# A perceiver block with eight experts: the gate and up weights of experts 4 to 6 split into fp16 halves, and attention's similarities ahead of its table entries

## The chip, the cores and the metric

The kernel runs on the 8 cores of one Trainium2 chip. Every core works on one of 8 batch items with its own copy of all the weights; the cores don't exchange anything. The metric is the device time in microseconds of the slowest core, from one launch.

## The reference

Each batch item has 64 tokens of width 256 and a context of 1601 rows of width 256. Three sublayers follow one another, each added to its input after a layer norm:

```
x = x + xattn(layernorm(x), ctx)       # 3 rounds: softmax over slots, weighted mean of ctx, GRU cell
x = x + attn(layernorm(x))             # 16 heads of 64, with a position term looked up in a table
x = x + ffn(layernorm(x))              # 8 experts, the 2 best of each token

# attn, for each head
sim = q @ k.T * scale
pos = min(reversed cumulative sum of sigmoid(sim), 63)
E   = q @ pos_emb                      # the table of entries, one per integer position
sim = sim + interpolate(E, pos)
out = softmax(sim) @ v

# ffn, for expert e
gate, up = split(x @ gate_up_w[e])     # 256 -> 2 x 512
out_e = (silu(gate) * up) @ down_w[e]  # 512 -> 256
y = sum over the 2 best experts of share_e * out_e
```

All inputs are fp32.

## The kernel before, in words

The program is written engine by engine. Each engine runs its own list in the order written out by hand, and semaphores order the lists against one another. So an engine that waits holds back all that stands behind the wait in its list.

**Attention.** `project` makes queries and keys in fp16 passes, `sims(g)` makes, for a half g of the heads, the similarities (PSUM bank 4 + g, `SIM`) and the table entries (bank 6 + g, `EP`) in fp32, a matmul of the one kind beside one of the other kind in the other half of the array's rows and columns. ScalarE turns `SIM` into half gates (`half_gates`, L577) and copies `EP` twice (`both_tables`, L580 and L581). VectorE builds the running sums of the gates and from them, bit by bit, picks entries (`shift_pick`, L1417), ScalarE following with copies (`move`). TensorE meanwhile runs `idle` matmuls on zeros (L663, 128x512 fp16), then two matmuls that make the fractional part (L918, L919, bank `REST`), more `idle` ones, and then adds the picked entry and its two neighbours to `SIM` (`into_scores`, L925). VectorE takes the largest (L1443), softmax follows, and `merge_heads` (L972) makes the output projection with `wo`.

**Between attention and the experts.** VectorE adds the residual (L1471, `x2`), a layer norm goes through VectorE, TensorE, GpSimd (L353), VectorE (L1069, `xn`), TensorE (transpose, L672) and ScalarE (`x3T`, L629). TensorE makes the router's logits (L1027), VectorE finds the two best experts in a chain of some ten small instructions from L1478 on.

**Experts.** Each expert's gate and up weights (1 MB, `gu_of(e)`) and down weights (0.5 MB, `dn_of(e)`) are loaded by SP's queue in the order of the experts, from the moment that the last GRU step is done; both loads count on `in_ex[e]`, which stands at 32 when both have landed. On TensorE `up(e)` (L1000) makes 4 fp32 matmuls with 512 columns into one of three PSUM banks: two halves c of the contraction, two halves h of the outputs, where h picks the upper or the lower 64 rows of the output. ScalarE makes the tanh of the gate (L640), VectorE makes `sg` (L1491) and `hid` (L1508), `turn_hidden` transposes two experts' hidden rows (L1009), ScalarE copies them (L633), and `down(e)` (L1019) adds to one accumulator. TensorE's order is up 0, 1, 2, turn 0, then for each e: up(e + 3), down(e), with a turn behind down 1 and 3 and 4 and 5. `up(e)` waits until `hid` of expert e - 3 is done, since it takes that bank.

Of the kernel before, what the change touches and what calls it, by code (L numbers as in the profile page):

```python
# [19 lines left out]
ALU = mybir.AluOpType  # L20
# [7 lines left out]
WS = 64.0  # L28
# [11 lines left out]
def perceiver_program(nc, d, shapes):  # L40
# [15 lines left out]
    with ExitStack() as ctx:  # L56
# [110 lines left out]
        def gu_of(e):  # L167
            return gu_early[:, e] if e < LATE else gu_late[e - LATE]

        def dn_of(e):  # L170
            return dn_early[:, e] if e < LATE else dn_late[e - LATE]
# [32 lines left out]

        x3T = over(C * N)
        lg8 = over(E)
        eq = over(E)
# [25 lines left out]
            h_turned x1b_done x_split_hi x_split_lo xT32_done q_proj k_proj v_proj q_taken k_taken v_taken  # L233
            sim_full gate_tanh gate_made pads_made tab_made moved picked up_done down_part cope_added
            logit_done p_exp p_done aT_full aT_done
            o_full y_full x3T_done logits_full e2_in e2_out
            even_cast rest_made up_full th_done sg_done hid_done hT_full hT_done down_done y_done mask_made step""".split()
        S = {n: sem(n) for n in names}
# [7 lines left out]
         h_turned, x1b_done, x_split_hi, x_split_lo, xT32_done, q_proj, k_proj, v_proj, q_taken, k_taken,  # L246
         v_taken, sim_full, gate_tanh, gate_made, pads_made, tab_made, moved, picked, up_done, down_part, cope_added,
         logit_done, p_exp, p_done, aT_full,
         aT_done, o_full, y_full, x3T_done, logits_full, e2_in, e2_out,
         even_cast, rest_made, up_full, th_done, sg_done, hid_done, hT_full, hT_done, down_done, y_done, mask_made, step) = (S[n] for n in names)  # L250

# [180 lines left out]
        def _(act):  # L432
# [145 lines left out]

            def both_tables(g):
                act.activation(tab[:, 0, hv[g], 0:N], EP[g], ACT.Copy)  # L580
                act.activation(tab[:, 1, hv[g], 0:N], EP[g], ACT.Copy).then_inc(tab_made, 1)  # L581

            half_gates(0)
            both_tables(0)
            half_gates(1)
            act.wait_ge(gate_tanh, 2)
            act.activation(gate[:, hv[1]], gate[:, hv[1]], ACT.Copy, bias=-0.5, scale=0.5).then_inc(gate_made, 1)
            both_tables(1)

# [35 lines left out]
            take_heads(1)  # L625


            act.wait_ge(ln_turned, 3)
            act.activation(x3T, T, ACT.Copy).then_inc(x3T_done, 1)  # L629
            def take_hidden(k):  # L630
                act.wait_ge(hT_full, k + 1)
                e0, many = turns[k][0] % 4, len(turns[k])
                act.activation(hidT[:, e0:e0 + many].rearrange("p k c n -> p (k c n)"), HT[k % 2][:, 0:many * C * P],  # L633
                               ACT.Copy).then_inc(hT_done, 1)

            for e in range(E):
                act.wait_ge(up_full, e + 1)
                if e > 1:
                    act.wait_ge(sg_done, e - 1)
                act.activation(th[:, e % 2], UP[e % UPS][:, 0:FH], ACT.Tanh, scale=0.5).then_inc(th_done, 1)  # L640
                if e == 0:
                    act.wait_ge(e2_in, 1)
                    act.activation(top[:, 3:4], top[:, 2:3], ACT.Exp).then_inc(e2_out, 1)
                if e in (2, 4, 6):
                    take_hidden(e // 2 - 1)
            take_hidden(3)
            take_hidden(4)


        @block.tensor  # L650
        def _(pe):
# [227 lines left out]
            def project(w, out, g, done):  # L879
# [3 lines left out]
                last.then_inc(done, 1)  # L883

            def sims(g):

                pe.wait_ge(q_taken, g + 1)
                pe.wait_ge(k_taken, g + 1)
                for r0 in range(2):
                    for i in range(HT4):  # L890
                        t = g * HT4 + i
                        for out, r, mov in ((SIM[g], r0, kT[:, t]), (EP[g], 1 - r0, pos_tab[:])):
                            rows = slice(r * DH, (r + 1) * DH)
                            last = pe.matmul(out[rows, i], qT[rows, t], mov[rows], start=(i == 0), stop=(i == HT4 - 1))
                last.then_inc(sim_full, 1)
# [14 lines left out]

            sims(1)
            values(0)
            values(C - 1).then_inc(v_proj, 1)

            idle(3, 22)

# [3 lines left out]
            idle(3, 2)  # L920
            pe.wait_ge(picked, 8)
            idle(3, 3)

# [69 lines left out]
            def up(e):  # L993

                pe.wait_ge(in_ex[e], 32)
                if e >= UPS:
                    pe.wait_ge(hid_done, e - UPS + 1)
                for c in range(C):
                    for h in range(C):
                        last = pe.matmul(UP[e % UPS][h * N:(h + 1) * N], x3T[:, c * N:(c + 1) * N],  # L1000
                                         gu_of(e)[:, c, h].rearrange("p g n -> p (g n)"), start=(c == 0),
                                         stop=(c == C - 1))
                last.then_inc(up_full, 1)
# [40 lines left out]
        def _(dve):  # L1044
# [421 lines left out]
            for g in range(2):  # L1466
                dve.wait_ge(o_full, g + 1)
                dve.tensor_copy(oT[:, 1, 2 * g:2 * g + 2], O[g][1].rearrange("p (u n) -> p u n", n=N)).then_inc(heads_done[g], 1)
            dve.wait_ge(y_full, 1)
            dve.wait_ge(x1b_done, 1)  # L1470
# [106 lines left out]
```

## Time and profile before

| | us |
|---|---|
| median of 3 runs | 131.14 (122.14 to 131.32) |
| the profiled execution | 121.85 |
| its span on the slowest core (core 4) | 119.5 |
| spans of the other cores | 118.5 to 119.4 |
| TensorE busy | 107.7 (90%) |
| VectorE busy | 71.2 (60%) |
| ScalarE busy | 55.4 (46%) |
| GpSimd busy | 28.0 (23%) |
| HBM read | 20.97 MB |

The span is the time from a core's first to its last instruction; 2.35 us of the profiled execution's time lie around it. Each core's times are counted from its own first instruction. TensorE's share contains the idle matmuls on zeros (27.7 us busy in 103 instructions), so it doesn't say by itself where TensorE is the bound.

### The profile page before, as it was taken

How to read it: one execution, taken by the hardware profiler on the slowest of the kernel's cores; microseconds unless marked ns; L12 is line 12 of the kernel's file. 1: busy time of each engine (PE TensorE's matmuls, PEld its weight loads, DVE VectorE, ACT ScalarE, POOL GpSimd, SP SyncE). 2: the span in 40 equal slices, each digit the busy share in tenths (PEclk: the TensorE clock that was granted, in tenths of full speed). 3: DMA queues.
4: the chain of work that ended last, by engine and by line, in shares of the span. 5: the costliest groups of instructions: out<-in, count | busy, mean ns of one | idle time of the engine just before them, and what ended most of it. 6: DMA issues, size and time to landing. Idle time of an engine off the chain costs nothing.

```text
span 119.5 us, 3272 instructions; the slowest of 8 cores (118.5 to 119.5 us)
## 1 busy us (share of the span) xinstructions
PE 107.7 (90%) x1316; PEld 69.3 (58%) x1316; DVE 71.2 (60%) x248; ACT 55.4 (46%) x173; POOL 28.0 (23%) x36
## 2 busy tenths in 40 slices
PE   5978989988896998969989998999899999999992
PEld 2556857667496854957634953456373335555581
DVE  5289597895559646595473369995533673323210
ACT  4017999991379933699500271722410123131320
POOL 4052087996030291304901000000001000000000
PEclk9999999999999999999999999999999999999999
DMA  3999999997000000000029999999999995000000
GB/s 60 227 289 258 347 374 335 313 304 312 8 5 0 5 0 0 5 0 5 0 58 396 336 271 307 339 333 299 347 322 354 335 339 195 1 0 5 3 0 22
DMA packets 4925, 21.24 MB, mean 178 GB/s; under 512 B 941, under 2 KB 1455, under 8 KB 3503
## 3 DMA queue, kind: packets, MB, share of 16 engines
q1 hardware_dynamic: 4623, 20.77, 53.6%
q10 hardware_dynamic: 288, 0.27, 0.7%
q8 instruction: 10, 0.16, 0.6%
q14 instruction: 4, 0.03, 0.1%
HBM read 20.97 MB, written 0.07 MB: 176 GB/s over the span
## 4 chain that ended last, share of the span: by engine, by line
PE 40%; issue 27%; DVE 19%; ACT 7%; POOL 5%; POOLq 1%; DVEq 0%
PE bank L1000 12%; PE bank L656 6%; PE bank L1019 6%; PE bank L663 6%; PE bank L813 4%; ACT aqk L445 2%; PE bank L1009 2%; POOL arena L392 2%; DVE e L1149 2%; DVE mx L1155 1%; DVE e L1202 1%; ACT e L495 1%; POOL A L385 1%; DVE arena L1279 1%; PE bank L747 1%
## 5 line engine op out<-in xcount | busy, mean ns | idle before, releaser
L663 PE MATMUL bank<-idle 128*128 128x512 f16 x103 | 27.7, 402 | 2.1 <-DVE idle L1082 1.2
L663 PEld LDWEIGHTS bank<-idle 128*128 128x128 f16 x103 | 10.1, 106 | 13.7 <-issue 4.9
L813 PE MATMUL bank<-arena,e 128*64 128x129 f32 x156 | 9.9, 276 | 2.2 <-DVE e L1202 2.2
L495 ACT ACTIVATE e<-e,shift,rinv 128x64 f32<-128x64 f32 x27 | 11.5, 429 | 0.4 <-DVE shift L1162 0.4
L360 POOL TENSOR_TENSOR aqk<-aqk 128x1024 f16<-128x1024 f32 x4 | 8.4, 2132 | 11.6 <-ACT aqk L487 5.9
L813 PEld LDWEIGHTS bank<-arena,e 128*64 128x64 f32 x156 | 8.5, 135 | 3.5 <-DVE e L1202 3.2
L353 POOL TENSOR_TENSOR ln_r<-ln_var,minus_half 128x1 f32<-128x1 f32 x3 | 1.7, 566 | 35.0 <-DVE ln_var L1063 35.0
L640 ACT ACTIVATE arena<-bank 128x256 f32<-128x256 f32 x8 | 3.1, 384 | 12.7 <-PE bank L1000 12.7
L1491 DVE SCALAR_TENSOR_TENSOR arena<-arena,bank 128x256 f32<-128x256 f32 x8 | 3.4, 420 | 9.0 <-ACT arena L640 9.0
L656 PE MATMUL bank<-q,arena 128*128 128x64 f16 x234 | 8.0, 193 | 0.7 <-DVE arena L1279 0.6
L656 PEld LDWEIGHTS bank<-q,arena 128*128 128x128 f16 x234 | 7.4, 98 | 1.8 <-DVE arena L1279 1.2
L656 PE MATMUL bank<-h,arena 128*128 128x64 f16 x144 | 6.4, 193 | 1.2 <-DVE h L1269 0.9
L1000 PE MATMUL bank<-gu_early,arena 128*64 128x512 f32 x32 | 7.3, 597 | 0.0
L656 PEld LDWEIGHTS bank<-h,arena 128*128 128x128 f16 x144 | 5.5, 98 | 2.6 <-DVE h L1269 1.9
L704 PE MATMUL bank<-arena 128*128 128x512 f32 (+1 forms) x16 | 5.6, 491 | 0.0
L495 ACT ACTIVATION_READ_ACCUMULATOR e<-e,shift,rinv 128x1 f32 x27 | 5.1, 189 | 0.0
L1019 PEld LDWEIGHTS bank<-dn_early,arena 128*64 128x64 f32 x64 | 3.8, 137 | 2.3 <-issue 2.3
L1279 DVE TENSOR_TENSOR arena<-bank,arena 128x512 f16<-128x512 f32 (+1 forms) x7 | 4.4, 646 | 1.2 <-ACT arena L440 1.2
L1508 DVE SCALAR_TENSOR_TENSOR arena<-arena,bank 128x256 f32<-128x256 f32 x8 | 3.8, 481 | 1.6 <-PE bank L1009 1.4
L1202 DVE TENSOR_TENSOR e<-e,rw 128x256 f32<-128x256 f32 (+2 forms) x12 | 4.5, 375 | 0.4
L633 ACT ACTIVATE arena<-bank 128x512 f32<-128x512 f32 (+1 forms) x5 | 2.6, 512 | 4.2 <-PE bank L1009 4.2
L445 ACT ACTIVATE aqk<-arena 128x256 f16<-128x256 f32 x11 | 4.4, 409 | 0.0
(203 smaller groups left out, 214.4 us busy)
## 6 DMA issues: line engine op xcount, KB each, us to landing
gu_early<-in_gu SPq DMA_DIRECT2D x4, 1024.0 KB, 11.6
aqk<-in_aqk SPq DMA_DIRECT2D x1, 2048.0 KB, 19.5
dn_early<-in_dn SPq DMA_DIRECT2D x4, 512.0 KB, 13.6
aqk<-in_gu SPq DMA_DIRECT2D x2, 1024.0 KB, 24.0
arena<-in_gu SPq DMA_DIRECT2D x2, 1024.0 KB, 26.1
arena<-in_ctx_main SPq DMA_DIRECT2D x3, 516.0 KB, 7.8
av<-in_av SPq DMA_DIRECT2D x1, 1024.0 KB, 21.4
wo<-in_wo SPq DMA_DIRECT2D x1, 1024.0 KB, 20.2
```

Of the source, the lines that this page charges most:

```text
L360: pool.tensor_tensor(aqk16[:, w, 1, c], aqk32[:, w, c], aqk16[:, w, 0, c], ALU.subtract).then_inc(aw_lo, 1)
L445: ins = act.activation(junk[:, t].rearrange("p (c n) -> p c n", c=C), X[:, t, :, 0:P], ACT.Square, accum_out=ms[:, t:t + 1])
L495: ins = act.activation(e32[:, t], e32[:, t], ACT.Exp, scale=rinv[:, t:t + 1], bias=shift[:, t:t + 1], accum_out=sm[:, t:t + 1])
L656: ins = pe.matmul(out, stat(a, c), mov(b, c), start=(first and i == 0), stop=(last and i == len(todo) - 1))
L663: pe.matmul(bank[:, b, :], idle16[:, 0:P], idle16[:], start=True, stop=True)
L704: last = pe.matmul(FOLD[e][part], wv[:, o, e * P:(e + 1) * P], wihT[:, o, g0:g1], start=(o == 0), stop=(o == C - 1))
L813: last = pe.matmul(U[c * N:(c + 1) * N], e32[:, t], X[:, t, c], start=(t == 0), stop=(t == MT - 1))
L1000: last = pe.matmul(UP[e % UPS][h * N:(h + 1) * N], x3T[:, c * N:(c + 1) * N], gu_of(e)[:, c, h].rearrange("p g n -> p (g n)"), start=(c == 0),
L1019: last = pe.matmul(OUT[c * N:(c + 1) * N], hidT[:, e % 4, j, h * N:(h + 1) * N], dn_of(e)[:, f, c], start=(e == 0 and f == 0), stop=(e == ...
L1202: dve.tensor_tensor(e32[:, t0:t1], e32[:, t0:t1], bc(rw[:, t0:t1]), ALU.mult).then_inc(a_done, 1)
L1279: dve.tensor_tensor(XT16[:, 1, :, t0 * P:t1 * P], XTP[g], XT16[:, 0, :, t0 * P:t1 * P], ALU.subtract).then_inc(XT_lo, 1)
L1508: dve.scalar_tensor_tensor(hid[:, k], sg[:, k], share[:, e:e + 1], UP[e % UPS][:, FH:2 * FH], ALU.mult, ALU.mult).then_inc(hid_done, 1)
```

## The change

Two things are changed.

Experts 4, 5 and 6 (`HALVED`) get their gate and up weights in two fp16 halves. ScalarE makes the high half, 64 times the weight rounded to fp16 (`high_up`, four pieces of 128x512 for an expert), VectorE makes the low half, what is left (`low_up`, four pieces). `x3T` is split in the same way into `x3T16`. `up(e)` then makes three passes in fp16 (high by high, low by high, high by low), 12 matmuls in place of 4. The halves of expert 4 go where the value weights `av` were, those of expert 5 where `wo` was, those of expert 6 where expert 0's weights were. The pieces are put between the work that ScalarE and VectorE have. The tanh's scale and the shares of the three experts take the factor 64 back.

In attention TensorE makes the similarities of both halves of the heads first, then the entries of both; a separate semaphore (`ep_full`) tells ScalarE of the entries, which it copies behind both halves' gates. Of the idle matmuls three of 22 are gone, and further on a wait for the eighth pick with the three idle matmuls behind it.

```diff
@@ table entries after similarities (ScalarE)
             def both_tables(g):
+                act.wait_ge(ep_full, g + 1)
                 ...
             half_gates(0)
-            both_tables(0)
             half_gates(1)
             act.wait_ge(gate_tanh, 2)
             act.activation(gate[:, hv[1]], ..., bias=-0.5, scale=0.5).then_inc(gate_made, 1)
+            both_tables(0)
             both_tables(1)
@@ ScalarE, behind attention's last copies
             take_heads(1)
+            def high_up(e, c, h):
+                act.wait_ge(in_ex[e], 32)
+                act.activation(gu16_of(e)[:, 0, c, h], gu_of(e)[:, c, h].rearrange("p g n -> p (g n)"), ACT.Copy,
+                               scale=WS).then_inc(ex_hi, 1)
+            for c in range(C):
+                for h in range(C):
+                    high_up(LATE, c, h)
             act.wait_ge(ln_turned, 3)
             act.activation(x3T, T, ACT.Copy).then_inc(x3T_done, 1)
+            act.wait_ge(x3T_done, 1)
+            act.activation(x3T16[:, 0], x3T, ACT.Copy).then_inc(x3_hi, 1)
+            act.wait_ge(y_full, 1)
+            for c in range(C):
+                high_up(LATE + 1, 0, c)
...
+                if e == 0:
+                    for h in range(C):
+                        high_up(LATE + 1, 1, h)
+                elif e in (1, 2):
+                    for h in range(C):
+                        high_up(LATE + 2, e - 1, h)
@@ TensorE, attention
+            def head_products(g, out, mov_of):
+                for i in range(HT4):
+                    t = g * HT4 + i
+                    for r in range(2):
+                        rows = slice(r * DH, (r + 1) * DH)
+                        last = pe.matmul(out[rows, i], qT[rows, t], mov_of(t)[rows], start=(i == 0),
+                                         stop=(i == HT4 - 1))
+                return last
...
-            pe.wait_ge(in_pos, 16)
             sims(0)
+            sims(1)
+            entries(0)
             pe.wait_ge(xT32_done, 1)
             pe.wait_ge(in_av, 16)
-            sims(1)
+            entries(1)
             values(0)
             values(C - 1).then_inc(v_proj, 1)
-            idle(3, 22)
+            idle(3, 19)
             ...
             idle(3, 2)
-            pe.wait_ge(picked, 8)
-            idle(3, 3)
@@ TensorE, up(e)
+                if e in HALVED:
+                    pe.wait_ge(x3_lo, 1)
+                    pe.wait_ge(ex_lo, C * C * (e - LATE + 1))
+                    for a, b in PASSES:
+                        for c in range(C):
+                            for h in range(C):
+                                last = pe.matmul(UP[e % UPS][h * N:(h + 1) * N], x3T16[:, a, c * N:(c + 1) * N],
+                                                 gu16_of(e)[:, b, c, h], ...)
@@ VectorE
+            def low_up(e, k):
+                c, h = divmod(k, C)
+                dve.wait_ge(ex_hi, C * C * (e - LATE) + k + 1)
+                dve.scalar_tensor_tensor(gu16_of(e)[:, 1, c, h], gu_of(e)[:, c, h]..., WS,
+                                         gu16_of(e)[:, 0, c, h], ALU.mult, ALU.subtract).then_inc(ex_lo, 1)
+            low_up(LATE, 0)
             dve.wait_ge(y_full, 1)
             dve.wait_ge(x1b_done, 1)
             link(dve.tensor_tensor(x2[:], x1b[:], Y, ALU.add))
             ...
             ln_normal(2, x2[:])
+            low_up(LATE, 1)
+            low_up(LATE, 2)
             dve.wait_ge(logits_full, 1)
...
+                if e == 0:
+                    link(dve.tensor_scalar(share[:, LATE:LATE + 3], share[:, LATE:LATE + 3], WS ** -2, None, ALU.mult))
+                    dve.wait_ge(x3_hi, 1)
+                    dve.tensor_tensor(x3T16[:, 1], x3T, x3T16[:, 0], ALU.subtract).then_inc(x3_lo, 1)
+                    low_up(LATE, 3)
+                elif e == 1:
+                    low_up(LATE + 1, 0)
+                    low_up(LATE + 1, 1)
+                elif e == 2:
+                    low_up(LATE + 1, 2)
+                    low_up(LATE + 1, 3)
+                    low_up(LATE + 2, 0)
+                elif e == 3:
+                    for piece in range(1, C * C):
+                        low_up(LATE + 2, piece)
```

## Rows read from the trace of the kernel before

**Rows 1.** The page: shares of the span, and granted clock and DMA share in 40 slices.

```profile
PE 107.7 (90%) x1316; PEld 69.3 (58%) x1316; DVE 71.2 (60%) x248; ACT 55.4 (46%) x173; POOL 28.0 (23%) x36
...
PEclk9999999999999999999999999999999999999999
DMA  3999999997000000000029999999999995000000
```

**Rows 2.** The chain that ended last, experts: start us, us, what.

```profile
93.17 5.20 PE bank L1000 x24
98.37 0.58 PE bank L1009 x4
...
100.82 0.87 PE bank L1019 x16
101.69 1.72 PE bank L1000 x8
```

**Rows 3.** Timeline of TensorE, attention's heads and scores: start us, us, engine line.

```profile
68.01 0.27 PE L894 MATMUL bank<-kT,arena 64*64 64x64 f32 x1
...
69.87 0.22 PE L894 MATMUL bank<-pos_tab,arena 64*64 64x64 f32 x1
69.88 0.22 PE L894 MATMUL bank<-kT,arena 64*64 64x64 f32 x1
...
77.32 1.02 PE L918 MATMUL bank<-arena,const 128*128 128x512 f32 x2
...
79.03 1.24 PE L663 MATMUL bank<-idle 128*128 128x512 f16 x5
80.11 2.75 PE L925 MATMUL bank<-arena,const 128*128 128x256 f32 x12
```

**Rows 4.** Timeline of VectorE, attention and the norm behind it.

```profile
69.73 0.29 DVE L1388 TENSOR_SCALAR arena<-arena 128x256 f32<-128x256 f32 x1 [1.19 <-ACT arena L577]
...
78.41 0.78 DVE L1417 COPY_PREDICATED arena<-arena 128x252 f32<-128x252 int16 x2 [0.20 <-ACT arena L594]
...
91.67 0.35 DVE L1069 TENSOR_SCALAR xn<-x,ln_md,ln_r 128x128 f32<-128x128 f32 x1 [0.68 <-POOL ln_r L353]
```

**Rows 5.** DMA answers of cores 0 and 7: expert 4's down weights, issue to landing.

```profile
66.79 0.71 SPq L328 DMA_DIRECT2D aqk<-in_dn  x1
aqk<-in_dn SPq DMA_DIRECT2D x1, 512.0 KB, 23.4
...
66.98 0.43 SPq L328 DMA_DIRECT2D aqk<-in_dn  x1
aqk<-in_dn SPq DMA_DIRECT2D x1, 512.0 KB, 22.4
```

**Rows 6.** VectorE's residual (x2) on cores 0 and 7; their spans.

```profile
88.88 0.29 DVE L1471 TENSOR_TENSOR x<-x1b,bank 128x128 f32<-128x128 f32 x1 [1.61 <-PE bank L972]
...
89.03 0.29 DVE L1471 TENSOR_TENSOR x<-x1b,bank 128x128 f32<-128x128 f32 x1 [1.61 <-PE bank L972]
...
core 0: 119.3 us, clock 1.000
...
core 7: 119.4 us, clock 1.000
```

**Rows 7.** Groups by line and shape, whole span: busy us, mean ns of one.

```profile
L456 ACT ACTIVATE arena<-arena 128x512 f16<-128x512 f32 x3 | 1.8, 622 | 0.0
...
L1279 DVE TENSOR_TENSOR arena<-bank,arena 128x512 f16<-128x512 f32 x6 | 4.0, 686 | 1.2 <-ACT arena L440 1.2
L1184 DVE SCALAR_TENSOR_TENSOR arena<-bank,iw_ws,arena 128x512 f16<-128x512 f32 x2 | 1.5, 743 | 0.0
```

**Rows 8.** Timeline of VectorE and TensorE, logits to the first turn.

```profile
93.22 0.17 DVE L1478 COPY arena<-bank 128x8 f32<-128x8 f32 x1 [1.20 <-PE bank L1027]
...
97.66 0.48 DVE L1508 SCALAR_TENSOR_TENSOR arena<-arena,bank 128x256 f32<-128x256 f32 x1
98.30 0.65 PE L1009 MATMUL bank<-const,arena 128*128 128x128 f32 x4
```

More of the change, by code:

```diff
@@ L168, in gu_of, with gu16_of @@
             return gu_early[:, e] if e < LATE else gu_late[e - LATE]
+        HALVED = (LATE, LATE + 1, LATE + 2)
+        halves_in = [t.bitcast(F16).rearrange("p (a c h n) -> p a c h n", a=2, c=C, h=C)
+                     for t in (av[:].rearrange("p c k n -> p (c k n)"), wo[:].rearrange("p t c n -> p (t c n)"),
+                               gu_early[:, 0].rearrange("p c h g n -> p (c h g n)"))]
+        def gu16_of(e):
+            return halves_in[e - LATE]
         def dn_of(e):
@@ L205, in perceiver_program @@
         x3T = over(C * N)
+        x3T16 = over(C * N, F16).rearrange("p (a n) -> p a n", a=2)
         lg8 = over(E)
@@ L233, in perceiver_program @@
             h_turned x1b_done x_split_hi x_split_lo xT32_done q_proj k_proj v_proj q_taken k_taken v_taken
-            sim_full gate_tanh gate_made pads_made tab_made moved picked up_done down_part cope_added
+            sim_full ep_full gate_tanh gate_made pads_made tab_made moved picked up_done down_part cope_added
             logit_done p_exp p_done aT_full aT_done
             o_full y_full x3T_done logits_full e2_in e2_out
-            even_cast rest_made up_full th_done sg_done hid_done hT_full hT_done down_done y_done mask_made step""".split()
+            even_cast rest_made ex_hi ex_lo x3_hi x3_lo up_full th_done sg_done hid_done hT_full hT_done down_done y_done mask_made step""".split()
         S = {n: sem(n) for n in names}
@@ L246, in perceiver_program @@
          h_turned, x1b_done, x_split_hi, x_split_lo, xT32_done, q_proj, k_proj, v_proj, q_taken, k_taken,
-         v_taken, sim_full, gate_tanh, gate_made, pads_made, tab_made, moved, picked, up_done, down_part, cope_added,
+         v_taken, sim_full, ep_full, gate_tanh, gate_made, pads_made, tab_made, moved, picked, up_done, down_part, cope_added,
          logit_done, p_exp, p_done, aT_full,
          aT_done, o_full, y_full, x3T_done, logits_full, e2_in, e2_out,
-         even_cast, rest_made, up_full, th_done, sg_done, hid_done, hT_full, hT_done, down_done, y_done, mask_made, step) = (S[n] for n in names)
+         even_cast, rest_made, ex_hi, ex_lo, x3_hi, x3_lo, up_full, th_done, sg_done, hid_done, hT_full, hT_done, down_done, y_done, mask_made, step) = (S[n] for n in names)
         heads_done = [sem(f"heads_done{g}") for g in range(2)]
@@ L639, in _ @@
                     act.wait_ge(sg_done, e - 1)
-                act.activation(th[:, e % 2], UP[e % UPS][:, 0:FH], ACT.Tanh, scale=0.5).then_inc(th_done, 1)
+                act.activation(th[:, e % 2], UP[e % UPS][:, 0:FH], ACT.Tanh,
+                               scale=0.5 / WS if e in HALVED else 0.5).then_inc(th_done, 1)
                 if e == 0:
@@ L888, in sims, with entries @@
                 pe.wait_ge(k_taken, g + 1)
[L889 to L895, printed above, removed]
+                head_products(g, SIM[g], lambda t: kT[:, t]).then_inc(sim_full, 1)
+            def entries(g):
+                pe.wait_ge(in_pos, 16)
+                head_products(g, EP[g], lambda t: pos_tab[:]).then_inc(ep_full, 1)
             for g in range(2):
@@ L997, in up @@
                     pe.wait_ge(hid_done, e - UPS + 1)
[L998 to L1002, printed above, removed]
+                if e in HALVED:
[5 more added lines that the diff above has]
+                                last = pe.matmul(UP[e % UPS][h * N:(h + 1) * N], x3T16[:, a, c * N:(c + 1) * N],
+                                                 gu16_of(e)[:, b, c, h], start=((a, b) == PASSES[0] and c == 0),
+                                                 stop=((a, b) == PASSES[-1] and c == C - 1))
+                else:
+                    for c in range(C):
+                        for h in range(C):
+                            last = pe.matmul(UP[e % UPS][h * N:(h + 1) * N], x3T[:, c * N:(c + 1) * N],
+                                             gu_of(e)[:, c, h].rearrange("p g n -> p (g n)"), start=(c == 0),
+                                             stop=(c == C - 1))
                 last.then_inc(up_full, 1)
@@ L1468, in _ @@
                 dve.tensor_copy(oT[:, 1, 2 * g:2 * g + 2], O[g][1].rearrange("p (u n) -> p u n", n=N)).then_inc(heads_done[g], 1)
+            def low_up(e, k):
+                c, h = divmod(k, C)
+                dve.wait_ge(ex_hi, C * C * (e - LATE) + k + 1)
+                dve.scalar_tensor_tensor(gu16_of(e)[:, 1, c, h], gu_of(e)[:, c, h].rearrange("p g n -> p (g n)"), WS,
+                                         gu16_of(e)[:, 0, c, h], ALU.mult, ALU.subtract).then_inc(ex_lo, 1)
+            low_up(LATE, 0)
             dve.wait_ge(y_full, 1)
```

## The prediction

> **What bounds the kernel now.** I read the page's shares and slices first, then the chain that ended last, then the timelines of the places that the change touches, and last the loads' landings on every core. The shares [rows 1] say little, since TensorE's 90% holds 27.7 us of idle matmuls. The chain [rows 2] says more: from 93.17 us to the last expert it is all TensorE, with up(e) at 1.72 us, down(e) at 0.87 and a turn at 0.58. There a shorter up(e) is a shorter kernel, as long as nothing else comes late. In attention the bound changes hands. VectorE is the bound up to the tenth pick [rows 4], but then the first add into the scores (L925) starts at 80.11 us, at the end of five idle matmuls that ran from 79.03 [rows 3], though the ninth pick, the first of the two at 78.41 us [rows 4], was done by 78.9. The six adds (2.58 us of array time) and the two matmuls for REST ahead of the idle ones are TensorE's own chain, and VectorE's search for the largest (L1443) waits for it. Third, the DMA row shows load beside this: busy from slice 21 to slice 33, 63 to 101 us [rows 1]. In the kernel before nobody waits for it, because expert 4 isn't touched until 101.5 us. The change has readers of expert 4 that stand 12 us earlier, so the landings are what I price most carefully.
>
> **Attention.** The 32 matmuls of similarities and entries appear as 64 records that run two at a time, the second of a pair 0.01 us behind the first; from the first of the 64, at 68.01 us, to the last, at 69.88, 1.87 us pass [rows 3], 0.47 for each quarter. With the similarities first, SIM of the first half is there a quarter earlier, so VectorE's gate work starts at 69.26 in place of 69.73 [rows 4] and the picks end 0.47 earlier. ScalarE's table copies now come behind the gates: four copies of 0.38 us from 70.1 on are done at 71.6, and the first pick stands at 74.75, so that is free. On TensorE the second half's keys are ready about 0.1 us after sims(0) is done, so the order costs 0.13; three idle matmuls less take 3 x 0.215 = 0.65 off (five of them last 1.24 us with a tail of some 0.4). REST starts at 77.32 + 0.13 - 0.65 = 76.8 and ends 1.71 later at 78.5. Two idle matmuls follow, to 78.95; the wait and three idle matmuls are gone, and pick nine is ready at 78.4. The first add starts at 78.95 in place of 80.11 [rows 3]. VectorE's neighbour terms, 0.47 earlier, are ready when their adds come. So the output of attention comes 1.16 us earlier, if the array does pairs as now. If TensorE's part came to nothing, VectorE's 0.47 would be the low end.
>
> The pairs aren't quite the same, though. Now the two of a pair write two banks, afterwards (r = 0 and r = 1 of one `out`) both write one. No row shows 64-row pairs in one bank. The Trainium skill, page "TensorEngine Tiling (Array Packing)", section Restrictions and Gotchas, says that different row tiles cannot access the same PSUM bank at the same time. By that rule the 64 records would go one by one, 3.74 us in place of 1.87, the similarities' gain would be gone, and the first add would come at 80.11 + 1.87 + 0.13 - 0.65 - 0.65 = 80.8, 0.7 us later than now in place of 1.16 earlier. As the next part shows, the end hardly sees it, because another wait comes last.
>
> **The new wait behind attention.** On VectorE `low_up(4, 0)` stands ahead of the wait for y_full and so ahead of x2, the norm, the router and all experts. It waits for ScalarE's first high piece, which waits for `in_ex[4]` = 32, both loads of expert 4. The second of them lands on core 0 at 66.79 + 23.4 = 90.2 us, on core 7 at 66.98 + 22.4 = 89.4 [rows 5]; on the other six, by the same reading, at 87.2 to 89.3. Nothing in the change starts these loads earlier: SP issues them from the last GRU step on. Behind the landing come one high piece (0.62 us), one low piece (0.69 to 0.74, I take 0.70) [rows 7] and a semaphore, 1.37 us in all. So x2 can't start on core 0 before 91.56; now it starts at 88.88 [rows 6], and with attention's gain it could at 87.7. That is 2.68 us later than now, and attention's 1.16 us vanish wholly in it. Core 7: 90.75 against 89.03, 1.7 later [rows 6]; core 5: 2.0; cores 2 and 4: 0.8; core 1: 0.3.
>
> Hidden behind this wait: ScalarE's other three high pieces of expert 4 (1.9 us), since x3T comes more than 3 us after x2. The pieces of expert 5 follow x3T and find its loads landed (94.1 on core 0 by the same reading, x3T there at about 94.8). Those of expert 6 wait on core 0 until 99.4, when th(2) has to wait anyway, for the reason in the next part.
>
> **The experts.** VectorE is free from the end of xn (91.67 + 0.35 = 92.02) to the logits at 93.22 [rows 4, 8], 1.2 us. Two low pieces take 1.4: the router's chain starts 0.2 later. Behind hid(0) now stand the shares' scale (0.23), the low half of x3T (0.29) and a low piece (0.70), 1.2 us, ahead of sg(1) and hid(1). hid(1) ends at 98.14, and turn 0 starts at 98.30 [rows 8] right behind it, with TensorE idle before it for 0.1 to 0.8 us. So there is no slack: turn 0 comes 1.4 us later, and TensorE stands idle for that. The gain: up(4), up(5) and up(6) make 3 passes x 2 pairs of 512 columns at 0.215 us, 1.29 us in place of 1.72 [rows 2, 3], 0.43 each, 1.29 in all. Net of stall and gain: 0.1 us slower. Between turn 0 and turn 1 VectorE has five more low pieces (3.5 us) beside two rounds of sg and hid (1.8): 5.3 us against the 5.5 us that TensorE takes for turn 0, up 3, down 0, up 4 and down 1. That just fits; each 0.1 us more for a piece costs 0.3 there. After turn 1 VectorE has three pieces and all the time it needs.
>
> No row shows fp16 matmuls with 64-row outputs. Their nearest rows are the fp32 ones of the same shape, which run in pairs (8 records in 1.72 us [rows 2] at 512 columns), and the fp16 idle ones with full width. With pairs an up is 1.29 us, without pairs 12 x 0.215 = 2.58, 0.86 more than now. I take pairs, since the outputs lie as those of the fp32 ones do. If ScalarE's and VectorE's pieces cost nothing, the experts would be 1.3 faster, which is the other bound.
>
> **The sum.** Span of core 0: 119.3 + 2.7 + 0.1 = 122.1 us; core 7: 119.4 + 1.7 + 0.1 = 121.2 [rows 6]; core 5 the same; core 1: 118.7 + 0.3 + 0.1 = 119.1. With the 2.35 us around the span: 124.4 by core 0, 123.6 by the next ones. Landings move from one execution to the next, and the metric takes the latest core: 124.0 us. This is made against the profiled execution's 121.85, and it is 1.8% above it. The median of the runs shown, 131.14, is higher by 9.3 us; the lowest of them, 122.14, is the level that my sum starts from.
>
> **Rivals.**
> 1. *The landing isn't the last to come*: the loads land by 86.3 us (4 us earlier on core 0), or the wait doesn't hold VectorE. Then attention's 1.16 counts and the experts add 0.1: 121.85 - 1.1 = 120.8. Against it: on seven of eight cores the landing lies above y_full of now minus 1.37. For it: "landing" is the profile's reading of the queue, and nothing in the kernel before waits at it. Chance 0.12. If attention's pairs run one by one as well (0.3 of this case and of the forecast, whose end it leaves alone; it is what the tiling page of the Trainium skill would have), 121.85 + 0.7 + 0.1 = 122.7.
> 2. *TensorE's clock falls* (slower). Now TensorE never rests more than about a microsecond behind its start, and the clock row is full everywhere [rows 1]. With x2 held back to 91.56 on core 0 TensorE has only four idle matmuls behind the merge and then nothing from about 88.5 to 92.3, 3.8 us. If the clock falls to the lower of its two levels there, up 0 to up 2 take 3.44 us each while it lasts. The first 1.3 us of that hide under turn 0's stall. One up at half speed costs about 0.5 us after that, two 2.1, three 3.9: 124.9 to 128. It decides only on the cores with late landings. Chance 0.15.
> 3. *The fp16 products don't pair* (slower): three times 1.29 us more than I took, 124.0 + 3.9 = 127.9. Chance 0.05.
> 4. *The low pieces cost more than 0.70 us* or the stalls at turn 0 and turn 1 add up: at 0.85 us for each, 0.45 at turn 0 and 0.5 at turn 1 more: 125.0. Chance 0.13, within the slower side of my forecast.
> Forecast 0.55.
>
> **How the numbers follow.** The forecast's own range is 123.0 (the landings of core 4 decide) to 124.9. The range of 8 in 10 leaves out rival 1's lower end, rival 3 and the worst of rival 2: 121.5 to 126.0. What a measurement of this kernel can tell from no change is about 2%, 2.4 us: above 124.3 is slower. Of the forecast somewhat more than a fourth lies there, nearly all of rivals 2 and 3 and half of rival 4: 0.15 + 0.14 + 0.05 + 0.06 = 0.40. Faster by more than 2% would be under 119.4, below even rival 1: 0.03. The rest, 0.57, is within.
>
> **What would show it.** Behind the change the timeline of VectorE has the first low piece directly ahead of x2, released by ScalarE's first high piece, and that piece is released by a DMA of expert 4 at 88 to 90 us; x2 starts later than 88.9 us on core 0's like. TensorE has a gap of 2 to 4 us ahead of the norm's first matmul. The add into the scores (L925 now) starts near 79 us. Turn 0 has about 1.4 us of idle before it, up 4 to 6 take 1.3 us each, turn 1 follows its down without a gap. The prediction is wrong if x2 starts near 88 on every core, if the clock row shows anything but nines behind slice 29, or if an fp16 up takes 2.6 us.

## The result and the profile after

| | us |
|---|---|
| before, median, with one run more | 126.89 (122.14 to 131.32) |
| changed, median of 4 runs | 125.44 (123.85 to 127.09) |
| ratio, changed to before | 1.0136, 95% interval 1.0076 to 1.0195 |

The change makes the kernel slower by 1.4%, some 1.7 us. The interval lies wholly above 1, and wholly under the 2% that the prediction took for the least that a measurement can tell. The medians hold executions in which some cores were throttled whatever the kernel, more of them before than after; the ratio, like all the ratios below, counts neither those nor any execution more than 1.5% above the fastest of its kernel, the profiled one among them. That one took 125.92 us, with a span of 124.1 on core 7; the two that count took 123.85 and 124.96, with spans of 122.0 and 123.1.

First the spans and granted clocks of the cores in the profiled execution. Before, they stood at 118.5 to 119.5 us, all at 1.000.

```profile
core 0: 117.9 us, clock 1.000
core 1: 121.6 us, clock 1.000
core 2: 120.4 us, clock 1.000
core 3: 122.2 us, clock 0.986
core 4: 118.5 us, clock 1.000
core 5: 121.3 us, clock 1.000
core 6: 118.5 us, clock 1.000
core 7: 124.1 us, clock 0.972
```

The cores' spans, 1 us apart before, are 6 us apart now. Core 0 is 1.4 us faster than it was [rows 6], core 7 is 4.7 us slower. So the change does gain, and something that differs from core to core takes more than that. The timelines of ScalarE and VectorE on core 7 name it:

```profile
90.60 2.19 ACT L640 ACTIVATE av<-aqk 128x512 f16<-128x512 f32 x4 [3.65 <-DMA aqk<-in_dn]
```
```profile
91.26 0.69 DVE L1520 SCALAR_TENSOR_TENSOR av<-aqk,av 128x512 f16<-128x512 f32 x1 [4.30 <-ACT av L640]
91.87 0.28 DVE L1526 TENSOR_TENSOR x<-x1b,bank 128x128 f32<-128x128 f32 x1
```

ScalarE's first high piece waits 3.65 us for expert 4's down weights; VectorE's low piece waits 4.30 us for it; x2 (L1526, L1471 before) stands behind both, 1.27 us after the landing, at 91.87 in place of 89.03 [rows 6]. On core 0 the same loads landed at 86.65 and x2 began at 87.92.

TensorE on core 7 in the same stretch, and its granted clock in pieces of 2 us (columns: stretch, busy of TensorE, its weight loads, VectorE, ScalarE, GpSimd, clock, DMA share, GB/s):

```profile
88.47 1.04 PE L694 MATMUL bank<-idle 128*128 128x512 f16 x4
92.75 0.58 PE L699 MATMUL bank<-ln_mv,const 128*128 128x2 f32 x2 [3.25 <-DVE ln_mv L1102]
93.19 3.15 PE L694 MATMUL bank<-idle 128*128 128x512 f16 x7
96.14 0.42 PE L703 MATMUL bank<-const,xn 128*128 128x128 f32 x1
```
```profile
90.00:92.00 2.00, 0.00 (x0) 0.00 (x0) 0.74 (x2) 1.40 (x3) 0.00 (x0) 0.92 0.99 367
92.00:94.00 2.00, 1.25 (x4) 0.70 (x5) 1.14 (x7) 0.79 (x2) 0.00 (x1) 0.50 1.10 393
94.00:96.00 2.00, 2.00 (x6) 0.83 (x5) 1.41 (x3) 0.00 (x0) 0.56 (x1) 0.50 1.00 346
96.00:98.00 2.00, 2.00 (x14) 0.96 (x14) 0.15 (x2) 1.38 (x4) 0.00 (x0) 0.50 0.95 260
98.00:100.00 2.00, 2.00 (x10) 0.60 (x10) 1.69 (x10) 0.25 (x1) 0.00 (x0) 0.87 1.01 379
```

After an empty 3.25 us the clock is at 0.50, the lower level (1.2 GHz), until about 98.5. The seven idle matmuls meant to fill the norm's wait take 3.15 us in place of 1.67, and the transpose of xn queues behind them, though xn was ready at 94.9. From x2 to the first up it is 5.92 us on core 7 and 3.88 on core 0, and from x2 to the end of the span 32.2 against 30.0. So the low clock costs core 7 some 2.2 us. On core 3, the other core with a clock under 1, the same two differences are 1.3 us (5.19, and 31.3 to the end).

The parts that gained, on core 0 (answering to [rows 3], [rows 2] and [rows 8]):

```profile
67.59 1.36 PE L922 MATMUL bank<-kT,arena 64*64 64x64 f32 x32
68.76 1.13 PE L922 MATMUL bank<-pos_tab,arena 64*64 64x64 f32 x32
...
78.02 1.13 PE L962 MATMUL bank<-arena,const 128*128 128x256 f32 x4
79.32 1.99 PE L962 MATMUL bank<-arena,const 128*128 128x256 f32 x8 [0.17 <-DVE arena L1483]
...
91.80 5.35 PE L1047 MATMUL bank<-gu_early,arena 128*64 128x512 f32 x24
97.97 0.66 PE L1056 MATMUL bank<-const,arena 128*128 128x128 f32 x4 [0.82 <-DVE arena L1565]
...
101.20 1.47 PE L1041 MATMUL bank<-av,arena 128*64 128x512 f16 x12
102.49 1.04 PE L1066 MATMUL bank<-dn_early,arena 128*64 128x128 f32 x16
```

The first add into the scores comes 10.43 us behind the first similarity. Before, it was 11.44 us on five cores and 11.9 to 12.4 on cores 0, 2 and 4. A wait of 0.17 us for VectorE inside the adds is new. An fp16 up takes 1.29 us (101.20 to 102.49). From up 0 to turn 0 it is 6.17 us, before 5.28.

### The profile page after: what moved, and what is told of

Same layout as the page of the kernel before. It is cut to its first block, busy times and chain, and to the rows that moved or that the text cites. A ratio compares the mean times of both kernels' runs of the same rounds, so it can differ in the third digit from the quotient of the medians.

```text
span 124.1 us, 3316 instructions; the slowest of 8 cores (117.9 to 124.1 us)
## 1 busy us (share of the span) xinstructions
PE 108.9 (88%) x1322; PEld 70.7 (57%) x1322; DVE 78.2 (63%) x262; ACT 62.0 (50%) x186; POOL 28.3 (23%) x36
## 4 chain that ended last, share of the span: by engine, by line
PE 40%; DMA 19%; DVE 18%; issue 6%; POOL 5%; ACT 5%; SPq 5%; DVEq 0%; POOLq 0%
DMA aqk<-in_dn 19%; PE bank L694 9%; PE bank L687 6%; PE bank L1066 6%; PE bank L1047 5%; PE bank L844 4%; PE bank L1041 3%; SPq L337 3%; ACT aqk L454 2%; PE bank L1056 2%; SPq L336 2%; POOL arena L401 2%; PE bank L715 2%; DVE e L1196 1%; DVE mx L1202 1%
## 5 line engine op out<-in xcount | busy, mean ns | idle before, releaser
L694 PE MATMUL bank<-idle 128*128 128x512 f16 x97 | 28.5, 429 | 1.9 <-DVE idle L1129 1.2
L1520 DVE SCALAR_TENSOR_TENSOR av<-aqk,av 128x512 f16<-128x512 f32 x4 | 2.7, 686 | 4.3 <-ACT av L640 4.3
L476 ACT ACTIVATE hsq<-h 128x128 f32<-128x128 f32 x3 | 0.9, 309 | 7.4 <-DVE h L1164 5.5
## 6 DMA issues: line engine op xcount, KB each, us to landing
wo<-in_wo SPq DMA_DIRECT2D x1, 1024.0 KB, 20.9
```

## The experiments

All are edits of the kernel before or of the changed one, and each ratio is to the kernel before on the same chip.

**Attention's part alone**, on the kernel before: similarities, then entries, the tables behind the gates, 19 idle matmuls, no wait for the eighth pick.

```diff
             sims(0)
+            sims(1)
+            entries(0)
             ...
-            idle(3, 22)
+            idle(3, 19)
             ...
-            pe.wait_ge(picked, 8)
-            idle(3, 3)
```


> Attention's part of the change alone: similarities first, entries behind, the idle matmuls and the wait gone; all experts in fp32 as before. Landing theory (the change's gain in attention is real, and the new wait for expert 4's loads hides it): x2 starts some 1.2 us earlier after the first similarity than before, and the whole is 1.2 us faster, a ratio of 0.990 to the kernel before. Rival (the reordering itself is worth nothing or costs, since the pairs of matmuls now share a bank): ratio 0.997 to 1.005, and the 64 records of similarities and entries take 3.7 us in place of 1.9.

0.9914 (0.9886 to 0.9943): 1.05 us faster. All clocks 1.0, spans 118.4 to 119.1. The pairs in one bank run as fast as those in two. The size comes near the 1.16 that was forecast, but the cores don't all gain it. From the first similarity to x2 it is 20.0 us on every core now; before, it was 20.5 on five cores, and 20.9, 21.1 and 21.4 on cores 0, 4 and 2. What these three cores had is a pause of TensorE in the middle of the idle matmuls, for no wait that the profile shows. The kernel before, core 4 (the core of [rows 3]) and core 3:

```profile
71.89 1.47 PE L663 MATMUL bank<-idle 128*128 128x512 f16 x6
73.87 3.61 PE L663 MATMUL bank<-idle 128*128 128x512 f16 x16 [0.51 <-issue]
...
71.52 4.92 PE L663 MATMUL bank<-idle 128*128 128x512 f16 x22
```

So the reordering gains 0.48 us, which is VectorE's earlier start, and what it gains beyond that it gains on cores with such a pause, where fewer idle matmuls leave room for it: in the run with the gate and up loads first, below, core 6 paused 0.46 us and its x2 still came after 20.0 us. The time goes by the slowest core, and before the change that was core 4.

**The halves alone**: the changed kernel with attention's order, idle matmuls and wait of before.

```diff
             half_gates(0)
+            both_tables(0)
             half_gates(1)
             ...
-            both_tables(0)
             ...
-            idle(3, 19)
+            idle(3, 22)
```


> The fp16 halves of experts 4 to 6 alone; attention's order, idle matmuls and wait as before the change. Landing theory: x2 is released by the landing of expert 4's loads on the late cores, whatever attention does, so the time is that of the changed kernel, a ratio of 1.012 to the kernel before (1.008 to 1.017). Rival (all parts add up on one path): 1.2 us slower than the changed kernel, a ratio of 1.023.

1.0227 (1.0151 to 1.0302), the rival's number, though the interval overlaps the changed kernel's. Core 6 shows the same wait as the changed kernel:

```profile
90.33 2.19 ACT L639 ACTIVATE av<-aqk 128x512 f16<-128x512 f32 x4 [2.95 <-DMA aqk<-in_dn]
```

So x2 is released by the landing here too, and yet the whole isn't as fast as the changed kernel. The profiled execution counts in the ratio (124.60 us), and three of its cores have a clock of 0.986: from x2 to the end they take 31.0 to 31.3 us, core 0 at full clock 29.9. Both kernels were run again on one chip.

> The changed kernel once more, on the same chip as the halves alone: it is the reference for that. Ratio to the kernel before 1.010 to 1.018.

> The halves alone once more, beside the changed kernel on the same chip. The prediction has it that attention's gain doesn't reach the end, since the landing is last either way: the two agree within 0.4 us. Rival (attention's gain counts even here, because on many cores and in many executions the landing isn't that late): the halves alone are 0.8 to 1.2 us slower.

The changed kernel had one counted execution there, 124.02 us, too few for a ratio. The halves alone had 125.76 and 126.77, ratio 1.033 (1.0232 to 1.0429). All counted executions together: changed 123.85, 124.02, 124.96; halves alone 124.60, 125.60, 125.76, 126.19, 126.77. The halves alone are slower by 1.5 us of their means. That size is rough: the executions come from more than one chip, and 125.74 and 125.92 of the changed kernel, where a single late core decides as well, aren't counted, while 126.77 of the other is. With those two, and with 126.52 and 127.63 of the halves alone, the difference is 1.3 us. The forecast had it that the end hardly sees attention's gain. That didn't hold, and why it didn't is open: in both first profiles x2 follows the landing by 1.27 us on the late cores, the latest landing is at 90.3 and 90.6 us, and from x2 on a core at full clock takes 29.9 to 30.0 us in both.

**The wait alone**: attention's part and, ahead of x2, VectorE's wait for both loads of expert 4; nothing is split.

```diff
+            dve.wait_ge(in_ex[LATE], 32)
             dve.wait_ge(y_full, 1)
```


> The attention-only kernel with one thing more: VectorE waits for both loads of expert 4 ahead of x2, but nothing is split. Landing theory: the wait alone, without any work for VectorE or ScalarE, gives most of the loss back: 1.5 to 3 us slower than the attention-only kernel, a ratio of 1.005 to 1.013 to the kernel before, with granted clocks under 1 on the cores whose loads land last. Rival (it is the pieces' own work on ScalarE and VectorE that costs): the same as the attention-only kernel within 0.4 us.

1.0074 (1.0023 to 1.0125), against 0.9914 for the same kernel without the wait: one wait, with no work behind it, costs 2.0 us. VectorE on core 4:

```profile
90.27 0.29 DVE L1479 TENSOR_TENSOR x<-x1b,bank 128x128 f32<-128x128 f32 x1 [2.93 <-DMA aqk<-in_dn]
```

The profiled execution had all clocks at 1.0, with x2 at 90.3 at the latest and nothing on TensorE for up to 1.45 us; in others single cores stood at 0.986, so the 2.0 us hold some of the clock's price too.

**The first piece later**: the low piece 0 of expert 4 goes behind the norm, piece 2 behind hid(0).

```diff
-            low_up(LATE, 0)
             dve.wait_ge(y_full, 1)
...
+            low_up(LATE, 0)
             low_up(LATE, 1)
-            low_up(LATE, 2)
...
+                    low_up(LATE, 2)
```


> The changed kernel with the first low piece of expert 4 behind the norm in place of ahead of x2; the third goes behind hid(0) with the fourth. Landing theory: x2 follows y_full on every core, no gap on TensorE ahead of the norm, clocks back at 1.0; ScalarE's four high pieces can still hold x3T on the latest cores by up to 1.5 us, and VectorE has one piece more ahead of hid(1), 0.6 us. So 1.5 to 2.5 us faster than the changed kernel: a ratio of 0.992 to 1.002 to the kernel before. Rival (the work costs, not the wait): 0.6 us slower than the changed kernel, a ratio of 1.018.

1.0122 (1.006 to 1.0183), nothing gained. x2 did come early on every core (87.4 to 88.5), and TensorE had no gap ahead of the norm. But where the loads landed late (90.99 on core 4) ScalarE's four high pieces held x3T until 93.09, and on three cores up 0 came 0.6 to 1.2 us later behind x2 than on the early ones. And the next wait came right behind. Core 2, ScalarE:

```profile
95.02 1.15 ACT L640 ACTIVATE wo<-arena 128x512 f16<-128x512 f32 x2 [2.26 <-DMA arena<-in_dn]
```

The high pieces of expert 5 wait for that expert's loads, ahead of tanh 0, and behind hid(0) VectorE has two low pieces now. From up 0 to turn 0 it took 7.2 to 8.0 us on the four late cores, against 6.8 on the early ones. On cores 2 and 6 the clock fell in this second gap, to 0.50 from 102 us on for core 2, so "clocks back at 1.0" was wrong as well. The wait had moved to ScalarE's list. My price for it, up to 1.5 us, left out expert 5's loads and the clock.

**Expert 4's loads ahead of expert 3's**:

```diff
-            for e in range(E):
+            for e in (0, 1, 2, 4, 3, 5, 6, 7):
```


> The changed kernel with SP's loads in the order of experts 0, 1, 2, 4, 3, 5, 6, 7: expert 4's 1.5 MB are asked for ahead of expert 3's, nothing else is changed. Landing theory: they land some 4 to 5 us sooner, by 86 us, ScalarE starts its high pieces right behind attention's last copy, x2 follows y_full on every core, and all clocks stay at 1.0. Attention's 1.1 us and the experts' 0.4 us both show: a ratio of 0.986 to 0.990 to the kernel before. Rival (the pieces' work costs, wherever the loads land): the changed kernel's 1.013 within 0.004.

1.0027 (0.9993 to 1.0062): 1.3 us of the loss are back, not all. x2 follows attention on all cores, 88.0 to 89.1, with no wait for a load. Core 6 shows what was next, on ScalarE and then on TensorE:

```profile
96.02 1.15 ACT L640 ACTIVATE wo<-arena 128x512 f16<-128x512 f32 x2 [2.96 <-DMA arena<-in_dn]
97.07 0.36 ACT L664 ACTIVATE arena<-bank 128x256 f32<-128x256 f32 x1
```
```profile
101.11 1.11 PE L1056 MATMUL bank<-const,arena 128*128 128x128 f32 x4 [2.74 <-DVE arena L1565]
102.15 3.68 PE L1047 MATMUL bank<-gu_early,arena 128*64 128x512 f32 x8
```

The high pieces of expert 5 wait for that expert's loads, and tanh 0 stands behind them. Turn 0 comes 8.1 us behind up 0, and after TensorE's gap of 2.74 us the clock is low: the up takes 3.68 us with its tail in place of 1.94. Core 2 has almost the same gap, 2.52 us, and keeps its clock. From x2 to the end core 2 takes 31.8 us, core 6 34.9, and a core without a wait 30.0. Clocks of 1.0 had been expected here too.

**More idle matmuls** ahead of the norm, 14 in place of 4:

```diff
-            idle(0, 4)
+            idle(0, 14)
             ln_means(2)
```


> The changed kernel with 14 idle matmuls in place of 4 ahead of the norm's first matmul, 2.15 us more of them, so that TensorE's empty stretch on the late cores shrinks from 3.5 to 1.4 us. The loads land as late as before. Clock theory (part of the loss is the lower clock that follows the empty stretch, some 2 us on the latest core): clocks at 1.0 on all cores, the slowest core 1 to 2 us faster than with the change, ratio 1.000 to 1.006 to the kernel before, while cores with early landings lose up to 1.7 us. Rival (the lower clock only falls where there is slack): ratio 1.013 to 1.020.

Only one execution in seven counts, 123.59 us, so the time settles nothing. The profiled one is that execution, and it has a core 7 with almost the same landing as the changed kernel's core 7, x2 at 91.76 (91.87):

```profile
88.52 3.19 PE L694 MATMUL bank<-idle 128*128 128x512 f16 x14
92.64 0.38 PE L699 MATMUL bank<-ln_mv,const 128*128 128x2 f32 x2 [0.92 <-DVE ln_mv L1102]
92.88 1.67 PE L694 MATMUL bank<-idle 128*128 128x512 f16 x7
```

The empty stretch is 0.92 us in place of 3.25, the clock stays at 1.0, and the span is 121.7 us in place of 124.1. From x2 to the first up: 3.87 against 5.92. In each of the changed kernel's four executions some core stands alone with a clock of 0.986 or 0.972; in none of these seven does one. The cores under 1 here are neighbours in pairs, as the kernel before shows them too. So a late landing costs twice, once by itself (2.8 us on core 7) and once by the clock (2.2 us on core 7, 1.3 on core 3).

**hid(1) first**: shares, low half of x3T and low piece 3 behind hid(1).

```diff
-                if e == 0:
+                if e == 1:
                     link(dve.tensor_scalar(share[:, LATE:LATE + 3], ...))
                     ...
                     low_up(LATE, 3)
-                elif e == 1:
                     low_up(LATE + 1, 0)
-                    low_up(LATE + 1, 1)
                 elif e == 2:
+                    low_up(LATE + 1, 1)
                     low_up(LATE + 1, 2)
                     low_up(LATE + 1, 3)
-                    low_up(LATE + 2, 0)
                 elif e == 3:
-                    for piece in range(1, C * C):
+                    for piece in range(C * C):
```


> The changed kernel with VectorE's shares, the low half of x3T and the fourth low piece behind hid(1) in place of hid(0), the later pieces one place later each. The loads land as before. The prediction's term for the stall at turn 0 (measured 0.9 us of 6.2 from up 0 to turn 0, 5.3 before the change): it goes, and 0.9 us with it, if hid(3) is still in time for turn 1: ratio 1.005 to 1.008. Rival (turn 0 has slack behind it, or the stall moves to turn 1): the changed kernel's 1.013.

1.0094 (1.0043 to 1.0144). The interval doesn't part it from the changed kernel, but up 0 to turn 0 is 5.28 us on every core. The profiled execution counts in the ratio, and it has the price of the clock within itself. Core 0, then core 3, whose x2 come at 91.50 and 91.62:

```profile
92.38 0.38 PE L699 MATMUL bank<-ln_mv,const 128*128 128x2 f32 x2 [3.03 <-DVE ln_mv L1102]
92.62 1.67 PE L694 MATMUL bank<-idle 128*128 128x512 f16 x7
...
92.51 0.59 PE L699 MATMUL bank<-ln_mv,const 128*128 128x2 f32 x2 [2.69 <-DVE ln_mv L1102]
92.96 3.03 PE L694 MATMUL bank<-idle 128*128 128x512 f16 x7
```

Core 0 keeps its clock over the longer gap, core 3 (0.986) doesn't, and its span is 121.9 us against 120.6.

**Both**: expert 4's loads first and hid(1) first.

> Both: expert 4's loads ahead of expert 3's, and VectorE's extra work behind hid(1). If the loss is the landing and the stall at turn 0, and the two add: 1.1 us from attention and 1.3 us from three shorter ups, nothing lost: 2.4 us faster than the kernel before, ratio 0.980. If only the landing mattered: 0.988.

0.991 (0.9869 to 0.9951), 1.2% better than the loads' order alone. Not 0.980, for the wait named above.

**Experts 4 and 5 ahead of 3**, with and without hid(1) first:

```diff
-            for e in range(E):
+            for e in (0, 1, 2, 4, 5, 3, 6, 7):
```


> The changed kernel with loads in the order 0, 1, 2, 4, 5, 3, 6, 7 and VectorE's extra work behind hid(1). With expert 4's loads moved alone, ScalarE's first two high pieces of expert 5 waited for that expert's loads ahead of tanh 0 (2.96 us on the latest core). Landing theory: now expert 5 lands by 92 us, no core waits ahead of turn 0, all clocks at 1.0, up 0 to turn 0 takes 5.3 us on every core: ratio 0.979 to 0.984 to the kernel before. Rival (expert 3, asked for later, or expert 6 now becomes the late one, at turn 0 or at tanh 2): ratio 0.990 as with expert 4's loads alone.

> The changed kernel with loads in the order 0, 1, 2, 4, 5, 3, 6, 7 and nothing else changed. Landing theory: the whole of attention's 1.1 us and the experts' net 0.4 us show, ratio 0.986 to 0.989 to the kernel before, and 0.9 us slower than with VectorE's work behind hid(1) as well. Rival (another load comes last): 1.000 or above.

With hid(1) first 0.9957 (0.9892 to 1.0022), without it one counted execution, 122.25 us, and no ratio. Neither had a wait for a load ahead of turn 0 (5.28 and 6.18 us from up 0, on cores at full clock). The rival was right: expert 6 had become the late one. Core 2 of the first, ScalarE:

```profile
100.60 1.15 ACT L640 ACTIVATE gu_early<-arena 128x512 f16<-128x512 f32 x2 [3.79 <-DMA arena<-in_dn]
101.66 0.37 ACT L664 ACTIVATE arena<-bank 128x256 f32<-128x256 f32 x1
```

tanh 2 and the copy of turn 0 stand behind it, and down 0 waits 2.08 us for that copy.

**Gate and up loads first.** The pieces need the gate and up weights alone, but wait for both loads of their expert. So: all gate and up loads but the last go first, and the two kinds of load get semaphores of their own.

```diff
-            for e in range(E):
+            for kind, e in (("gu", 0), ("gu", 1), ("gu", 2), ("gu", 4), ("gu", 5), ("gu", 3), ("gu", 6), ("dn", 0),
+                            ("dn", 1), ("dn", 2), ("dn", 3), ("gu", 7), ("dn", 4), ("dn", 5), ("dn", 6), ("dn", 7)):
...
-                act.wait_ge(in_ex[e], 32)
+                act.wait_ge(in_ex[e], 16)
...
-                pe.wait_ge(in_ex[e], 32)
+                pe.wait_ge(in_ex[e], 16)
...
+                pe.wait_ge(in_down[e // 4], 64)
```


> The changed kernel with gate and up loads first, in the order 0, 1, 2, 4, 5, 3, 6, then down 0 to 3, gate and up 7, down 4 to 7; pieces and up(e) wait for the gate and up load alone, down(e) for its group of four down loads. Expert 6's gate and up weights are then the 7th MB and land near 84 to 86 us, so ScalarE waits for no load anywhere. Landing theory: clocks at 1.0, every core alike, attention's 1.1 us and the experts' net 0.4 us show: ratio 0.986 to 0.990 to the kernel before. Rival (the split work costs by itself): 1.000 or more.

0.9855 (0.9789 to 0.9921). All clocks 1.0, spans 118.0 to 118.7, no wait for a load anywhere from 84 us on. This is the change's work without its wait: 1.8 us faster than the kernel before.

> The same with VectorE's shares, low half of x3T and fourth low piece behind hid(1). 0.9 us less again, since up 0 to turn 0 goes from 6.2 to 5.3 us: ratio 0.979 to 0.983. If the stall only moves to turn 1: 0.988.

0.9775 (0.9726 to 0.9823), the fastest of all, from two executions, 119.56 and 119.75 us: 2.75 us faster than before. TensorE on core 0 goes from up to turn without a gap, and turn 1 is in time:

```profile
92.50 5.35 PE L1047 MATMUL bank<-gu_early,arena 128*64 128x512 f32 x24
97.78 0.65 PE L1056 MATMUL bank<-const,arena 128*128 128x128 f32 x4
...
102.30 1.04 PE L1067 MATMUL bank<-dn_early,arena 128*64 128x128 f32 x16
103.28 0.66 PE L1056 MATMUL bank<-const,arena 128*128 128x128 f32 x4
```

> Attention's part of the change and all experts in fp32, with the same order of loads as the two others. Nobody waited for a load in this kernel with the old order, so the order is worth nothing here: ratio 0.991 as before, within 0.003. If it came out at 0.985, the loads' order would be worth something by itself.

0.9927 (0.9882 to 0.9972): with all experts in fp32 the order of the loads is worth nothing. What it repairs is the wait that the halves brought in.

## Why the prediction was right or wrong, point by point

**The level: wrong.** The sum was made on the profiled execution, 121.85 us, and gave 124.0, 1.8% above it; measured is 1.4% (1.0136), within the class of less than 2% that had the largest chance, 0.57. But the number stood beside a median of 131.14, and against that it reads as a gain of 5%, where the change is a loss. The step that failed is in the part on the sum, where the text says that the median is 9.3 us higher and then lets the lowest run be the level, without carrying the difference (2.1 us slower) over to the median. The chances (0.4 slower, 0.03 faster by over 2%) were for the difference, the time wasn't.

**Attention's 1.16 us: right for the time, half of it by luck.** By itself it measured 1.05. The sum took core 4's rows for the common case, and they hold a pause of TensorE among the idle matmuls that five of the eight cores didn't have. There the gain is 0.48 us, which is the 0.47 that the prediction named as its low end, from VectorE. On core 4 it is 1.13 us, and as that was the slowest core, the time gained about as much.

**The pairs in one bank: right.** The rule of the Trainium skill (page "TensorEngine Tiling (Array Packing)", section Restrictions and Gotchas), by which two row tiles can't use one bank at once, would have made 3.7 us of the 64 records. They took from 67.59 to 69.89 with the wait for the second half's keys, and the 32 of the entries 1.13 us with their tail. The measurement decides against the rule here.

**That the landing comes last and x2 waits for it: right** in place, releaser and size, not in which core. Forecast: 1.37 us from landing to x2, measured 1.27; latest core 2.7 us later, measured 2.8. But core 0, forecast as the latest from its own landing, had the earliest (86.65 for 90.2), and core 7 the latest: the order of the cores didn't carry over from one execution to the next, only the spread did. The wait alone costs 2.0 us. The 2.35 us around the span were 1.8 here, half a microsecond that no step of the sum foresaw.

**That the end hardly sees attention's gain: wrong, cause open.** The halves without it are 1.3 to 1.5 us slower.

**The stall at turn 0: mis-sized.** Forecast 1.4 us, measured 0.89. Low pieces in a row come every 0.60 us, not 0.70; the shares' scale takes 0.16 and not 0.23; and the two pieces ahead of the router cost no measurable time (4.08 us from x2 to the router's first step, as before). The gain of the ups, 1.29 us, came as forecast, and turn 1 was in time, so the experts are 0.4 us faster net, not 0.1 slower (from x2 to the end on core 0: 30.0 us, before 30.4). Where nobody waits for loads the halves gain 0.9855 against 0.9927 without them, with intervals that overlap.

**The fall of the clock: right as a mechanism, its chance of 0.15 wrong, its price short of a term.** Something other than nines in the clock row behind slice 29 was to show the prediction wrong, and the row has 7, 5 and 6 in slices 30 to 32. In all four executions the slowest core had a granted clock under 1 (0.972, 0.986, 0.95, 0.986; in the third its neighbour had the same, as pairs of cores also have in the kernel before, so that one may have another cause). Priced were half-speed ups, partly hidden under the stall. What pays most is the seven idle matmuls at 0.43 us each in front of xn's transpose, ahead of every expert. On the latest core the low clock cost 2.2 us, on core 3 (0.986) 1.3. The page "TensorE: Matmul & The Clock Gate" (section The HAM clock gate) of the Trainium skill has 1.2 and 2.4 GHz as the two levels; the 0.50 in the clock column agrees. The likeliest case should have held landing and clock together: 119.4 + 2.8 - 0.4 + 2.2 = 124.0 us of span, and core 7 has 124.1.

**The other rivals.** fp16 products of 64 output rows do pair: 12 in 1.29 us.

## What to carry to other kernels

When work is moved ahead so that it reads data which nobody waited for until then, look up when that data lands on every core, and what stands behind the new wait in its engine's list. Order the loads by their first new reader and by kind: moving whole experts forward only handed the wait from expert 4 to 5 to 6, while loading what the pieces read ahead of what they don't took it away, and turned 1.4% slower (0.8 to 2.0) into 1.5% faster (0.8 to 2.1). Idle matmuls that keep the clock up have to cover the longest wait of the latest core; here the seven behind the gap took 3.15 us in place of 1.67, in front of all experts. And before one core's rows are taken for the kernel, lay them beside the same rows of another core: core 4's pause made attention's gain look twice as large as it was on most cores.

## What the runs showed of the hardware that was not expected

- With the same program and the same bytes, the moment at which one load's last byte lands differs by 4 us between the cores of one execution (86.65 to 90.60 us for expert 4). A metric of the slowest core turns that spread into time.
- An empty stretch of 3.25 us on TensorE was followed by the lower clock, one of 0.92 us wasn't, with the same work around it. Between them the length alone didn't decide: of two cores of the changed kernel with 2.07 us each, core 3's clock fell and core 2's didn't, and one with 3.03 us kept it (hid(1) first, core 0). On core 7 the lower clock stayed from 92 to about 98.5 us.
- In a run of 22 idle matmuls without any wait between them, TensorE paused for 0.29, 0.51 and 0.75 us on three of eight cores, each time behind the sixth. What holds it there is not shown.
- Pairs of matmuls in different row halves that write the same PSUM bank, in its upper and lower 64 partitions, ran as fast as pairs in two banks.
